# V by two full-width products in a new order of the tick, with the stages around the attention pass rebuilt

**Profiler page.** One profiled execution on the slowest core, in us unless ns is written; L12 is line 12 of the kernel. 1 busy time (PEld: TensorE's weight loads), 2 busy tenths in 40 slices (PEclk: granted clock), 3 DMA queues, 4 the chain that ended last, 5 costly groups with the idle time before them and its releaser, 6 DMA issues. The chain is left out here.

```text
span 3229.8 us, 160669 instructions; the slowest of 8 cores (3198.3 to 3229.8 us)
## 1 busy us (share of the span) xinstructions
PE 2940.3 (91%) x71806; PEld 2231.2 (69%) x71806; DVE 2171.5 (67%) x2664; ACT 1861.7 (58%) x4083; POOL 1477.0 (46%) x2052
## 2 busy tenths in 40 slices
PE   8868999999999999999999999999999999943889
PEld 1127777777787777777777777777888788722443
DVE  8966777776777777777767777777667766612454
ACT  5645666666666666666666666666656656601120
POOL 0003555555655555555555555555555555410000
PEclk9989999999999999999999999999889988966665
DMA  9972222222222222222211111111111111073778
GB/s 313 335 234 76 87 91 86 84 83 84 84 84 84 84 83 84 84 83 84 71 58 57 60 56 65 62 58 58 54 47 57 57 57 44 5 202 125 263 254 283
DMA packets 80300, 340.71 MB, mean 105 GB/s; under 512 B 28540, under 2 KB 38332, under 8 KB 42752
## 3 DMA queue, kind: packets, MB, share of 16 engines
q1 hardware_dynamic: 79616, 330.43, 30.2%
HBM read 258.55 MB, written 71.57 MB: 102 GB/s over the span
## 5 line engine op out<-in xcount | busy, mean ns | idle before, releaser
L714 POOL TENSOR_SCALAR k_heads<-k_sb,head_mask 128x256 f32<-128x256 f32 x1024 | 476.9, 478 | 807.8 <-ACT k_sb L573 807.7
L622 DVE TENSOR_REDUCE peak<-score_banks 128x16 f32<-128x1024 f32 x512 | 626.9, 1224 | 143.4 <-PE score_banks L438 126.2
L626 DVE TENSOR_TENSOR shifted<-score_banks,peak 128x1024 f32<-128x1024 f32 x512 | 626.8, 1224 | 17.6
L649 DVE TENSOR_SCALAR q_sb<-qkv_banks,b_q 128x256 f32<-128x256 f32 x512 | 247.8, 484 | 580.1 <-ACT v_diag L580 580.1
L438 PE MATMUL score_banks<-k_heads,q_sb 32*64 32x128 f32 x16384 | 580.8, 278 | 5.2 <-issue 4.2
L561 ACT ACTIVATE log_sum<-value_bank 128x256 f32<-128x256 f32 x512 | 196.6, 384 | 669.0 <-PE value_bank L480 669.0
L454 PE MATMUL turn_bank<-ident,shifted 128*128 128x128 f32 x4096 | 572.5, 284 | 8.5 <-issue 4.6
L550 ACT ACTIVATE probs<-turn_bank 128x512 f32<-128x512 f32 x1024 | 556.1, 594 | 16.4 <-PE turn_bank L454 4.0
L438 PEld LDWEIGHTS score_banks<-k_heads,q_sb 32*64 32x64 f32 x16384 | 453.1, 134 | 82.6 <-issue 51.5
L454 PEld LDWEIGHTS turn_bank<-ident,shifted 128*128 128x128 f32 x4096 | 447.7, 143 | 32.6 <-issue 8.2
L728 POOL TENSOR_TENSOR folded<-xs 128x256 f32<-128x256 f32 x512 | 362.8, 730 | 159.6 <-DVE xs L663 159.6
(11 more groups left out here) (122 smaller groups left out, 2757.1 us busy)
## 6 DMA issues: line engine op xcount, KB each, us to landing
p_x<-in_x SPq DMA_DIRECT2D x64, 1024.0 KB, 7.7
xt<-in_x_t SPq DMA_DIRECT2D x64, 1024.0 KB, 5.0
xs<-in_x SPq DMA_DIRECT2D x64, 1024.0 KB, 5.3
x<-xs SPq DMA_DIRECT2D x32, 1024.0 KB, 4.6
p_x<-x SPq DMA_DIRECT2D x32, 1024.0 KB, 9.7
out<-p_x SPq DMA_DIRECT2D x32, 1024.0 KB, 8.8
wt<-in_w_mix SPq DMA_DIRECT2D x8, 2176.0 KB, 30.1
y<-width_modes SPq DMA_DIRECT2D x128, 18.0 KB
```

The source lines that it names most:

```text
L622: nc.vector.tensor_reduce(peak[:, t % 2, :], rows, axis=AX.X, op=ALU.max).then_inc(peak_ok, 1)
L626: nc.vector.tensor_tensor(shifted[:, t % 2].rearrange("p g w h n -> p (g w h) n"), rows, peak[:, t % 2, :].unsqueeze(2).to_broadcast([P, C ...
L714: last = nc.gpsimd.tensor_scalar(k_heads[:, c % 4, :, :, h, :].rearrange("p o w n -> p (o w) n"), k_sb[:, c % 2].rearrange("p o w n -> p ( ...
```

**Old kernel.**

- median of 3 runs: 3334.81 us (3208.51 to 3442.32)
- the profiled execution: 3231.63 us; span of its slowest core, core 7: 3229.8 us
- busy: TensorE, weight loads: 2940.3 us (91%), 2231.2 us (69%)
- busy: VectorE, ScalarE, GpSimd: 2171.5 us, 1861.7 us, 1477.0 us
- 1500 to 2700 us: TensorE busy 1158.20 of 1200 us, granted clock 0.95
- VectorE in a tick: peak 1224 ns, shifted 1224 ns, q_sb 484 ns, heads 416 ns
- GpSimd, k_heads: 478 ns, twice a tick
- the pass-4 sum on VectorE: 128 of 691 ns
- x1 loads and stores: 32 of 1024 KB each

**Computes.**

```python
# x: (4, 512, 512, 64) float32
# layer 0: window attention, 8x8 windows, 4 heads of 16
u = group_norm(x)                               # 32 groups
t = windows(u) + modulator                      # (16384 windows, 64 tokens, 64)
q, k, v = split(t @ w_qkv.T + b_qkv)
o = softmax(q * 16**-0.5 @ k.T) @ v             # per head
x = x + unwindow(o @ w_proj.T + b_proj)
# layer 1: spectral convolution, 32 x 17 modes
s = modes(rfft2(group_norm(x)))                 # (4, 32, 17, 64)
x = x + irfft2(einsum("bimn,mnio->bomn", s, W_real + 1j * W_imag))
```

**Change tried.** V (`project_v`) is two products per tick with 128 tokens stationary and the whole `w_v` moving; ScalarE spreads the result over `v_diag` in four operations. Q and K are a step of their own, later in the tick. The output projection goes by 64x64 products, one image row per tick, into the spare quarter of the Q/K banks; V and the width transform share another bank. The residual is added for one row per tick. ScalarE moves K behind Q's move. Strips run in the order of `image`, the half that is not output first; the last four strips stay in SBUF (`xs`). Constants, two strips of `x_t`, two weight blocks and the y rows are loaded in earlier passes. The mixing has the weights stationary and the modes moving, and its result is turned on TensorE, not moved by DMA. Pass 4 makes the next block's lines between products, in plain float32 where float32r with a high and a low part stood.

```diff
+def image(s, S):
+    return (s + S // 2) % S
...
             def body(s):
-                if live(s, 1):
-                    wait_item(sp, qkv_ps, s, -2, NC, NC)
+                if live(s, 1) and s:
+                    wait_item(sp, qk_ps, s, -2, NC, NC)
                     load_xt(s + 1)
-                if live(s, -3) and s - 3 < S // 2:
...
+                if s in (4, 6):
+                    g = s // 2 - 2
+                    sp.dma_start(early_w[:, MQ * g:MQ * (g + 1)].rearrange("p m n o -> p m (n o)"),
+                                 ext["w_mix"][MQ * g:MQ * (g + 1)].rearrange("m p e -> p m e")).then_inc(w_loaded[g], 16)
+                if s == S + 1:
+                    sp.wait_ge(qk_ps, NC * S)
+                    for i in range(2):
+                        sp.wait_ge(y_stored[i], 64 * (S - S // HQ) // 2)
+                    for i in range(HQ - 1):
+                        sp.dma_start(shared[:, KW * C * i:KW * C * (i + 1)], y_rows(y1, i, HQ)).then_inc(y_loaded[i], 16)
+                if live(s, -3) and S // 2 <= s - 3 < S - RING:
+                    wait_item(sp, x1_ok, s, -3, PS, PS)
                     slot = (s - 3) % RING
...
+                    sp.dma_start(x1[s - 3 - S // 2], xs[:, slot].rearrange("p r i a c -> p (r i a c)")).then_inc(stored[slot], 16)
                 if live(s, 1):
...
         def _(pe):
-            def project(s, c):
+            def project_qk(s, c):
                 if not live(s, -1, c):
                     return
-                wait_item(pe, xt_sum, s, -1, NG, NG)
-                wait_item(pe, q_ok, s, -1, NC, c)
+                wait_item(pe, k_ok, s, -1, NC, c)
                 tok = xt[:, (s - 1) % XT, CH * c:CH * (c + 1), :]
                 for i in range(2):
                     for odd in range(2):
                         for ab in range(2):
                             rows, to = slice(64 * ab, 64 * ab + 64), 64 * (ab ^ odd)
                             o = 512 * odd + P * i
-                            nc.tensor.matmul(qkv_banks[to:to + 64, o:o + P], w_qk[rows, i, 64 * ab:64 * ab + 64],
-                                             tok[rows, odd::2, :], start=True, stop=True)
-                for pair in range(CH):
-                    for ab in range(2):
...
-                            last = nc.tensor.matmul(qkv_banks[to:to + 64, o:o + 2 * HD], tok[rows, pair, :],
-                                                    w_v[rows, h].rearrange("p g k -> p (g k)"), start=True, stop=True)
-                last.then_inc(qkv_ps, 1)
+                            last = nc.tensor.matmul(qk_banks[to:to + 64, o:o + P], w_qk[rows, i, 64 * ab:64 * ab + 64],
+                                                    tok[rows, odd::2, :], start=True, stop=True)
+                last.then_inc(qk_ps, 1)
+            def project_v(s, c):
+                if not live(s, -1, c):
+                    return
+                wait_item(pe, xt_sum, s, -1, NG, NG)
+                wait_item(pe, vd_ok, s, -1, NC, c)
+                if c == 1:
+                    wait_item(pe, y_ok, s, -3, 2, 1)
+                if c == 5:
+                    wait_item(pe, y_ok, s, -3, 2, 2)
+                for q in range(2):
+                    tok = xt[:, (s - 1) % XT, CH * c + 2 * q:CH * c + 2 * q + 2].rearrange("p w n -> p (w n)")
+                    last = nc.tensor.matmul(yv_bank[:, (2 + q) * P:(3 + q) * P], tok, w_v[:], start=True, stop=True)
+                last.then_inc(v_ps, 1)
...
             def project_out(s, c):
-                off, g = ended(c)
...
                 wait_item(pe, heads_ok, s, off, NC, NC)
-                wait_item(pe, x1_ok, s, off, NG, g)
-                wait_item(pe, y_ok, s, off - 1, 2, 2)
-                for i in range(GRP):
-                    tok = heads[:, (s + off) % 2, GRP * g + i].rearrange("p w j -> p (w j)")
-                    last = nc.tensor.matmul(out_bank[:, i * P:(i + 1) * P], tok, w_out[:], start=True, stop=True)
+                wait_item(pe, x1_ok, s, off, PS, r)
+                if live(s, -1, c - 1):
+                    wait_item(pe, k_ok, s, -1, NC, c)
+                for i in range(2):
+                    tok = heads[:, (s + off) % 2, 2 * r + i].rearrange("p w j -> p (w j)")
+                    for side in range(2):
+                        for half in range(2):
+                            rows, to = slice(64 * half, 64 * half + 64), slice(64 * side, 64 * side + 64)
+                            o = 512 * (half ^ side) + 3 * P + C * i
+                            last = nc.tensor.matmul(qk_banks[to, o:o + C], tok[rows, to], w_out[rows, rows],
+                                                    start=True, stop=True)
                 last.then_inc(out_ps, 1)
...
             def tick(s, c):
                 scores(s, c - 2)
-                values(s, c - 4)
-                if c in (2, 4):
-                    width_transform(s, c // 2 - 1)
-                project(s, c)
                 turn(s, c - 3)
+                project_v(s, c)
                 project_out(s, c)
+                project_qk(s, c)
+                values(s, c - 3)
+                if c in (0, 4):
+                    width_transform(s, c // 4)
...
-            def spread(s, t):
+            def spread_v(s, t):
                 if not live(s, -1, t):
                     return
-                wait_item(act, qkv_ps, s, -1, NC, t + 1)
+                wait_item(act, v_ps, s, -1, NC, t + 1)
+                wait_item(act, value_ps, s, -1, NC, t - 7)
+                for odd in range(2):
+                    for h in range(2):
+                        src = yv_bank[64 * odd:64 * odd + 64, 2 * P:4 * P].rearrange("p (q h m k) -> p q h m k", q=2, h=2, k=HD)
+                        dst = v_diag[64 * h:64 * h + 64, t % NC].rearrange("p (q o g) a h k -> p q o (g a) h k", q=2, o=2)
+                        last = nc.scalar.activation(dst[:, :, odd, :, h, :], src[:, :, h], ACT.Copy)
+                last.then_inc(vd_ok, 1)
+            def move_k(s, t):
+                if not live(s, -1, t):
+                    return
+                wait_item(act, q_ok, s, -1, NC, t + 1)
                 wait_item(act, kh_ok, s, -1, NC, t - 1)
-                part = lambda lo, hi: qkv_banks[:].rearrange("p (b n) -> p b n", b=2)[:, :, lo:hi]
-                nc.scalar.activation(k_sb[:, t % 2].rearrange("p o w n -> p o (w n)"), part(P, 2 * P), ACT.Identity,
+                nc.scalar.activation(k_sb[:, t % 2].rearrange("p o w n -> p o (w n)"), halves(P, 2 * P), ACT.Identity,
                                      bias=b_in[:, 1:2]).then_inc(k_ok, 1)
-                wait_item(act, value_ps, s, -1, NC, t - 3)
-                for h in range(2):
-                    rows = slice(64 * h, 64 * h + 64)
...
-                    dst = v_diag[rows, t % 4, :, :, h, :].rearrange("p m a k -> p a m k")
-                    last = nc.scalar.activation(dst, src if h == 0 else src[:, ::-1], ACT.Copy)
...
             def tick(s, c):
-                inverse_sums(s, c - 4)
-                if c in (2, 4) and live(s, -3):
-                    half = c // 2 - 1
...
                 exponentials(s, c - 3)
-                if 1 <= c < 5 and live(s, -3):
-                    q = c - 1
...
-                    nc.scalar.activation(sq[:, q % 2, :], xs[:, (s - 3) % RING, 2 * q:2 * q + 2].rearrange("p r i a c -> p (r i a c)"),
-                                         ACT.Square).then_inc(sq_ok, 1)
+                spread_v(s, c)
+                move_k(s, c)
+                inverse_sums(s, c - 3)
+                if c in (0, 4):
+                    move_modes(s, c // 4)
...
                     return
-                wait_item(dve, vd_ok, s, -1, NC, t + 1)
+                wait_item(dve, qk_ps, s, -1, NC, t + 1)
                 nc.vector.tensor_scalar(q_sb[:, t % 4].rearrange("p o w n -> p o (w n)"),
-                                        qkv_banks[:].rearrange("p (b n) -> p b n", b=2)[:, :, 0:P], b_q[:], None,
+                                        halves(0, P), b_q[:], None,
                                         ALU.add).then_inc(q_ok, 1)
             def residual(s, c):
-                off, g = ended(c)
-                if g >= NG or not live(s, off):
-                    return
-                wait_item(dve, out_ps, s, off, NG, g + 1)
+                off, r = ended(c)
+                if not live(s, off):
+                    return
+                wait_item(dve, out_ps, s, off, PS, r + 1)
+                if live(s, -1, c):
+                    wait_item(dve, k_ok, s, -1, NC, c + 1)
                 slot = (s + off) % RING
-                if g == 0:
+                if r == 0:
                     dve.wait_ge(loaded[slot], ((s + off) // RING + 1) * 16)
-                row = xs[:, slot, 2 * g:2 * g + 2].rearrange("p r i a c -> p (r i a c)")
-                nc.vector.tensor_tensor(row, out_bank[:], row, ALU.add).then_inc(x1_ok, 1)
```

(156 more changed lines are left out.)

490 lines of the change are left out of this document (193 added, 297 removed).

**Forecast.** A 4.8 us ring of VectorE and ScalarE was to bound the attention tick, DMA the last pass. Savings of 105 + 10 + 35 + 60 = 210 us off 3230 gave 3020; predicted 3040 us, range 2920 to 3150.

**Outcome.** Change in run time: -10.0%.

The kernel after takes 2884.64 us (median of 4 runs, 2877.08 to 2900.72), 0.900 of the kernel before with a 95% interval of 0.893 to 0.907. The ratio leaves out executions in which the cores of one die ran at a lower granted clock, so the kernel before counts here with 3207.21 and 3208.51 us. The profiled execution of the kernel after took 2900.72 us.

The account below looks back on a forecast made before the run.

Parts of the forecast that it names:

- the attention pass: Main pass, TensorE setting the pace: tick from 5.01 to 4.8 us, 0.2 us over 520 ticks, saving 105 us.
- The ring: Attention tick: maximum, subtraction, Q move, K move, logarithm, exponential, normalise, then next maximum; 4.7 to 4.9 us, taken as 4.8.
- V by two products: Attention tick on TensorE: two full-width products at 0.54 us replace V's sixteen, 0.10 us less.
- Output projection: Attention tick on TensorE: eight 64x64 products cost 0.3 to 0.7 us, likely 0.36, 0.18 less; spread evenly over eight ticks.
- TensorE's need: Attention pass: TensorE needs about 4.5 to 4.6 us a tick after the change.
- handovers: Attention tick: passing between the ring's operations, added to its 4.6 us to give 4.7 to 4.9.
- the sum: Whole kernel: 105 + 10 + 35 + 60 = 210 us off the profiled 3230, so 3020.
- The start: Ahead of the attention pass: preloads save about 10 us of the stretch where TensorE idles.
- pass 3: Modes, between the passes: early weight blocks and no DMA of mixed modes, from some 130 us to 95.
- pass 4: Last pass: eight strips fewer loaded, DMA then limits; about 200 us with the start instead of 265.
- one pair of records replace four: Last pass: one pair of fp32 records was to replace four, part of the 60 us saving there.

**Why the prediction was wrong about the attention pass and nearly right about the rest.**

The forecast was 3040 us (2920 to 3150), with the kernel faster by over 2% as the likely case; it came out at 2884.64 us, 0.900 of the time before. The direction held. The term that failed is the attention pass: 105 us were forecast, and the profiles show 2603.9 us turned into 2377.0, 227 us less. The step in it is the length of the new tick: the forecast took a ring of operations on VectorE and ScalarE as its limit and put that at 4.8 us. The ring turns in 4.48 us and the tick came out at 4.545; 0.25 us over some 520 ticks is 130 us, about all that was missed.

- **Main cause.** A tick of the attention pass fell from 5.01 us to 4.545: the new order of the tick took most of TensorE's waits away, and the output projection by 64x64 products took 0.21 us off its work. The order is what the gain hangs on. With the value products (the probabilities times V) moved ahead of the output projection and of Q and K, and nothing else changed, the new kernel's tick goes from 4.545 us to 5.06, above the 5.01 of the old kernel, and the time to 3146.91 us: the whole gain of the pass is gone. In that order the exponentials (`probs`), values, Q, K and the next exponentials wait for one another in every tick (in 1800 us TensorE waits 153.7 us for probs and VectorE 170.8 us for Q). With the order of the change the exponentials run while TensorE makes V, the output projection, and Q and K, and both waits go to nearly nothing (none listed for probs, 3.6 us for Q). With Q and K's products put last in the tick instead, it took 4.90 us. In the old kernel the value products moved behind the projection, with ScalarE's spread of V moved to match, gave a ratio of 0.982, 58 us less.
- **V by two products.** The forecast took 0.10 us a tick off TensorE, by comparing busy times of groups. That step failed: from start to start V takes 0.54 us after and took 0.55. V by two products alone in the old kernel made it slower, ratio 1.0235: Q, K, V and the turn together take TensorE 0.05 us longer, and ScalarE's spread ahead of the exponentials goes by four operations of 268 ns instead of two of 372, so the waits for probs go from 52.1 to 149.9 us in 2000. In the new kernel, leaving out half of V's products gave 2871.29 us, 0.5% less, with intervals that overlap.
- **Output projection.** The forecast was 0.18 us a tick from the 64x64 products; by starts TensorE's cost falls from 0.50 us a tick to 0.29. With the full-width products put back the kernel took 2958.2 us, so the small ones are worth about 74 us; that is the second cause. The forecast for TensorE's need, 4.5 to 4.6 us a tick, comes near the 4.46 by starts, but partly by luck: it took 0.28 us off a busy time of some 4.84 us a tick (1158.20 of 1200 us), where by starts 0.21 us came off 4.67.
- **The ring of VectorE and ScalarE.** The forecast saw it, and sized it at 4.7 to 4.9 us by adding handovers to a sum of 4.6. It measures 4.48 (maximum at 1001.73 us, the next at 1006.21). The seven records add up to 4.62 us, and the handovers had the wrong sign. Where an operation needs the one ahead done, it starts 0.03 to 0.04 us behind that one's end, on the same engine or another (Q's move ends at 1004.59, K's starts at 1004.63). But at three places of the ring the next operation on the same engine does not need that, and starts about 0.1 us before the record ahead ends (the subtraction's record ends at 1004.21, Q's move starts at 1004.12). That the ring binds was right: with half of V's products left out TensorE waits 46.6 us in 1800 for the subtraction, and the tick stays at 4.52. The Trainium skill says the like in TensorEngine Tiling (Array Packing), PSUM Bottleneck: when tiling makes TensorE faster, the copies out of PSUM may become the limit. Six of the ring's seven operations read a PSUM bank here, and the 0.02 us that 0.22 us less of V bought agrees.
- **What the sum left out.** It set the old tick of 5.01 us against a new limit of 4.8, and never asked why the old one was 5.01. By starts the old TensorE needed about 4.67 us (4.11 for a tick with neither output projection nor wait, 0.89 for the output projection in four of eight, 0.44 for a width transform in two of eight). At a granted clock of 1.00 its tick was 4.97, so 0.30 us was waiting, and 0.04 of the 5.01 came from a stretch at 0.93. The new need is 4.46 (4.35 and 0.44 in two of eight) in a tick of 4.545. So of the 0.43 us at full clock half is work and half waiting. In the old kernel the value products waited for probs only in a tick that follows one without an output projection: from 998 to 1033 us four such ticks wait, 0.30 us each, and the four others do not. An output projection in every tick may thus take waits away by itself; no run tests that apart.
- **The other stages.** The start saved 3.7 us of the forecast 10, pass 3 39 of 35, pass 4 61 of 60. One step for pass 4 was misread: the sum had one pair of records replace four, and in fact two records per tile stay two (256 in all before and after). It did no harm: TensorE's busy time for them still fell, from 201.4 to 122.3 us, and DMA holds that stage after, with 291 GB/s at a share of 0.86 of the window and VectorE waiting 82.2 of 202 us for loads. These three stages were read from the two profiles and not run apart.

How the 227 us divide is known in part: 74 us by the run with the output projection put back; the other 153 are left, by subtraction, to the order and to the output projection being spread over all ticks. The effects do not simply add up: the value products' place alone saved 58 us in the old kernel, and undoing it in the new one cost 262.

**What to carry to other kernels.**

In a software pipeline across engines, write down for each tick which result closes a loop back to the same tick of the next round, and put independent products between an operation's input and its use; here undoing the order of unchanged work cost 262 us, undoing the cheaper output projection 74. Read a group's cost from start to start in the timeline, not from busy time, before forecasting what a cheaper form saves. When one engine gets faster, look for the ring that stands level with it: the last 0.22 us of V were worth 0.02.

**What was unexpected about the hardware.**

A 64x64 product of float32 cost TensorE the same with 32 moving columns as with 64: V's 32 records with 32 columns took 0.55 us and the output projection's 16 records with 64 take 0.29, 0.017 to 0.018 us a record, where Q and K's 16 with 128 take 0.54. So V's sixteen old products cost as much as two full-width ones, while the output projection, with 64 moving, went from 0.50 to 0.29 us a tick. The Trainium skill says of the first, in TensorEngine Tiling (Array Packing), Instruction Overhead, that a product with one moving column has the same latency as one with 60; these records agree.

What a group costs also depends on its neighbours. V's four full-width records take 0.45 us where the output projection behind them has the same shape, in the kernel with the full-width projection put back (1004.75 to 1005.20), and 0.54 where 64x64 products follow, in the kernel after. Q and K's 16 records take 0.49 us ahead of V's old 64x64 products and 0.60 ahead of V's full-width ones, with the same group in front of them. So next to a group of another shape V lost the 0.1 us that the forecast gave it; whether the change of shape itself is the reason is not shown.
